# Rolling GpSimd's unrolled indirect gathers into loops with copied indices, in a graph-network and expert kernel

## The diff under test

All 104 groups and 32 chunks were straight-line code, with indices read in place. Now the groups are worked in pairs, and of the 52 pairs the middle 50 run in a loop of 25 turns with two pairs each; chunks 2 to 31 run in a loop of 15 turns with two chunks each. An indirect DMA in a loop needs its index column at a fixed address, so a copy on GpSimd brings the indices of a pair (16 columns) or of a chunk (32 columns) to one half of `g_idx` or `f_idx`, and GpSimd waits for this copy before it issues. The semaphores `gate_g` and `gate_f` and their waits are gone; `apart` stays ahead of each group and each chunk, except ahead of the second group of the first pair.

```diff
-        g_idx = sb("g_idx", [P, 1, ET], I32)
+        g_idx = sb("g_idx", [P, 2, 2 * ET], I32)
...
+        f_idx = sb("f_idx", [P, 2, CH], I32)
...
-        gate_g, gate_f = sem("gate_g"), sem("gate_f")
+        fidx_cp = sem("fidx_cp")
...
         def apart(eng, to=0):
 
             if eng.engine == nc.gpsimd.engine:
-                return eng.tensor_tensor(scrap[:, to:to + 1], ones[:, 0:1], ones[:, 0:1], ALU.mult)
-            return eng.memset(scrap[:, 1:2], 0.0)
+                eng.tensor_tensor(scrap[:, to:to + 1], ones[:, 0:1], ones[:, 0:1], ALU.mult)
+            else:
+                eng.memset(scrap[:, 1:2], 0.0)
...
-            def gather_group(g):
-
-                s = g % 2
-                if g >= 2:
-                    pool.wait_ge(mm_done, g - 1)
-                    pool.wait_ge(gate_g, g - 1)
-                apart(pool, 4 * s).then_inc(gate_g, 1)
-                for j in range(ET):
-                    pool.indirect_dma_start(out=g_ring[:, s, j, :], out_offset=None, in_=hp_tab,
-                                            in_offset=bass.IndirectOffsetOnAxis(ap=srcT[:, g, j:j + 1], axis=0)
-                                            ).then_inc(gath[s], 16)
+            def gather_pair(p, h, first):
+
+                for s in range(2):
+                    if not first:
+                        pool.wait_ge(mm_done, 2 * p + s - 1)
+                        if s == 1:
+                            apart(pool, 4)
+                    if s == 0:
+                        pool.tensor_copy(g_idx[:, h, :], srcT[:, bass.ds(2 * p, 2), :].rearrange("p a j -> p (a j)")
+                                         ).then_inc(idx_cp, 1)
+                        pool.wait_ge(idx_cp, p + 1)
+                        apart(pool)
+                    for j in range(ET):
+                        pool.indirect_dma_start(out=g_ring[:, s, j, :], out_offset=None, in_=hp_tab,
+                                                in_offset=bass.IndirectOffsetOnAxis(
+                                                    ap=g_idx[:, h, s * ET + j:s * ET + j + 1], axis=0)
+                                                ).then_inc(gath[s], 16)
...
-            for g in range(GG):
-                gather_group(g)
+            gather_pair(0, 0, True)
+            with pool.Fori(0, (GG // 2 - 2) // 2) as i:
+                for k in (1, 2):
+                    gather_pair(2 * i + k, k % 2, False)
+            gather_pair(GG // 2 - 1, 1, False)
...
             def gather_chunk(c, s):
-                if c >= 2:
-                    pool.wait_ge(gate_f, c - 1)
-                apart(pool, 4 * s).then_inc(gate_f, 1)
+                pool.tensor_copy(f_idx[:, s, :], s_src[:, bass.ds(c * CH, CH)]).then_inc(fidx_cp, 1)
+                pool.wait_ge(fidx_cp, c + 1)
+                apart(pool)
                 for j in range(CH):
                     pool.indirect_dma_start(out=rec_in[:, s, j, :], out_offset=None, in_=src_tab,
-                                            in_offset=bass.IndirectOffsetOnAxis(ap=s_src[:, c * CH + j:c * CH + j + 1], axis=0)
+                                            in_offset=bass.IndirectOffsetOnAxis(ap=f_idx[:, s, j:j + 1], axis=0)
                                             ).then_inc(fgath[s], 16)
 
-            pool.wait_ge(gate_g, GG)
             pool.wait_ge(tab_out, 32 * NG)
...
             chunks = pool.value_load(row_i[0:1, 0:1], min_val=2, max_val=NCH)
-            for c in range(2, NCH):
-                with pool.If(chunks > c):
-                    pool.wait_ge(in_free, c - 1)
-                    gather_chunk(c, c % 2)
+            with pool.Fori(1, NCH // 2) as i:
+                for s in range(2):
+                    with pool.If(chunks > 2 * i + s):
+                        pool.wait_ge(in_free, 2 * i + s - 1)
+                        gather_chunk(2 * i + s, s)
```

More of the change, by code:

```diff
@@ L265, in gnn_ffn @@
                                                                 sem("far_mm"), sem("far_add"), sem("agg_done"))
-        oh_rdy, mm_done, add_done = sem("oh_rdy"), sem("mm_done"), sem("add_done")
+        idx_cp, oh_rdy, mm_done, add_done = sem("idx_cp"), sem("oh_rdy"), sem("mm_done"), sem("add_done")
         gath = [sem(f"gath{i}") for i in range(2)]
```

## The program it belongs to

```python
def _L0_gnn_ref(x, edge_vals, Wp, bp, W1, b1, W2, b2, src, dst):
    h = jax.nn.relu(x @ Wp.T + bp)
    hp = h ** 2.0
    msgs = edge_vals[:, None] * hp[src]                      # gather 1
    agg = jax.ops.segment_sum(msgs, dst, num_segments=N) ** 0.5
    return h @ W1.T + b1 + agg @ W2.T + b2

def _forward(x, edge_index, ...):
    h = (x_flat @ W_gat).reshape(M, HEADS, NUM_EXPERTS)
    a_src, a_dst = (h * att_src).sum(-1), (h * att_dst).sum(-1)
    e = leaky_relu(a_src[src] + a_dst[dst], 0.2)             # gather 2: h[src], a_src[src]
    alpha = softmax of e over the edges of each dst
    agg = segment_sum(h[src] * alpha[:, :, None], dst) + b_gat
    scores = _layernorm(agg, ln_gamma, ln_beta).mean over heads
    topk_s, topk_i = top_k(scores, 2); w = softmax(topk_s)
    return sum over experts of gate * (gelu(x @ W1[e] + b1[e]) @ W2[e] + b2[e])

x = x + _L0_gnn_ref(_layernorm(x), edge_weight, ...)
x = x + _L0_ffn_ref(_layernorm(x)[None], ...)[0]
```

## Baseline

| | us |
|---|---|
| median of 3 runs | 2537.34 |
| lowest, highest | 2535.46, 2538.73 |
| the profiled execution: time, span | 2535.46, 2533.4 |
| TensorE, VectorE, ScalarE, GpSimd busy | 1433.3, 1170.6, 349.6, 1759.7 |
| GpSimd, L454, first and last start | 92.6, 1208.4 |
| GpSimd, L506, first and last start | 1340.0, 2353.2 |

### Its profile

One profiled execution on the slowest core, in us unless ns is written; L12 is line 12 of the kernel. 1 busy time (PEld: TensorE's weight loads), 2 busy tenths in 40 slices (PEclk: granted clock), 3 DMA queues, 4 the chain that ended last, 5 costly groups with the idle time before them and its releaser, 6 DMA issues.

```text
span 2533.4 us, 22971 instructions
## 1 busy us (share of the span) xinstructions
PE 1433.3 (57%) x6355; PEld 1022.4 (40%) x6355; DVE 1170.6 (46%) x3147; ACT 349.6 (14%) x531; POOL 1759.7 (69%) x1887
## 2 busy tenths in 40 slices
PE   4432443343444443333777999999957878776000
PEld 3332333333444442333544655665534544444000
DVE  7577566667889885222453121212212121211398
ACT  2100000000000000000342232323312221222000
POOL 1488777777777777777257777777777777777530
PEclk8755665566666665555898999999988989888555
DMA  7231111112222221121133222222222212222765
GB/s 214 62 89 46 48 49 47 48 50 56 55 54 55 60 52 44 51 52 51 45 77 107 52 52 45 51 45 51 45 51 51 45 22 45 51 45 52 205 229 209
DMA packets 144762, 174.63 MB, mean 69 GB/s; under 512 B 61166, under 2 KB 113656, under 8 KB 144563
## 3 DMA queue, kind: packets, MB, share of 16 engines
q0 software_dynamic: 55424, 65.19, 13.4%
q1 hardware_dynamic: 76327, 76.53, 9.7%
q10 hardware_dynamic: 12940, 32.09, 3.7%
HBM read 114.90 MB, written 59.31 MB: 69 GB/s over the span
## 4 chain that ended last, share of the span: by engine, by line
POOL 65%; issue 21%; DVE 5%; PE 5%; DMA 1%; SPq 1%; ACT 1%; DVEq 0%; POOLq 0%; ACTq 0%
POOL ring L454 33%; POOL big_h L506 30%; DVE big_x L1534 2%; POOL scrap L300 1%; PE ps L830 1%; PE ps L847 1%; PE ps L735 1%; PE ps L831 1%; SPq L318 1%; PE ps L841 1%; POOL big_h L527 0%; PE ps L725 0%; DMA big_h<-carry_tab 0%; POOL adst_edge L488 0%; ACT big_t L609 0%
## 5 line engine op out<-in xcount | busy, mean ns | idle before, releaser
L454 POOL DMA_INDIRECT ring<-hp_tab,g_cols x832 | 838.3, 1008 | 249.6 <-issue 246.6
L506 POOL DMA_INDIRECT big_h<-src_tab,s_src x800 | 769.0, 961 | 240.0 <-issue 240.0
L768 PE MATMUL ps<-ring 128*128 128x128 f32 x1664 | 382.6, 423 | 683.1 <-issue 482.6
L768 PEld LDWEIGHTS ps<-ring 128*128 128x128 f32 x1664 | 357.9, 327 | 704.3 <-issue 650.9
L885 PE MATMUL ps<-big_t,big_x 128*128 (+1 forms) x896 | 380.2, 581 | 145.0 <-ACT big_x L634 125.3
L897 PE MATMUL ps<-big_x 128*112 128x256 f32 x1792 | 440.5, 389 | 10.1 <-ACT big_x L634 10.1
L1366 DVE TENSOR_TENSOR big_h<-big_h 128x128 f32<-128x128 f32 x25 | 7.5, 300 | 794.7 <-DMA big_h<-src_tab,s_src 794.7
L897 PEld LDWEIGHTS ps<-big_x 128*112 128x112 f32 x1792 | 304.2, 177 | 104.5 <-issue 21.4
L885 PEld LDWEIGHTS ps<-big_t,big_x 128*128 128x128 f32 x896 | 178.1, 204 | 315.1 <-issue 219.4
L1044 DVE TENSOR_SCALAR ring<-iota_row,g_cols 128x128 f32<-128x128 f32 x832 | 226.2, 365 | 6.5 <-PE ps L735 3.4
L591 ACT ACTIVATE hp_sb<-big_h 128x896 f32 (+1 forms) x7 | 6.7, 955 | 1152.7 <-DVE scrap L1276 1129.1
(11 more groups left out here) (286 smaller groups left out, 1129.3 us busy)
## 6 DMA issues: line engine op xcount, KB each, us to landing
y_tab<-ring ACTq DMA_DIRECT2D x14, 1792.0 KB, 7.6
big_t<-y_tab SPq DMA_DIRECT2D x9, 2048.0 KB, 10.1
ring<-hp_tab,g_cols POOLq DMA_INDIRECT x832
big_h<-src_tab,s_src POOLq DMA_INDIRECT x800, 2.4
rec_tab<-big_h SPq DMA_DIRECT2D x25, 384.0 KB
big_x<-x SPq DMA_DIRECT2D x7, 896.0 KB, 11.4
x_tab<-big_x SPq DMA_DIRECT2D x7, 896.0 KB, 4.8
big_x<-x_tab SPq DMA_DIRECT2D x1, 6272.0 KB, 22.4
```

The source lines that it names most:

```text
L454: pool.indirect_dma_start(out=g_ring[:, s, j, :], out_offset=None, in_=hp_tab, in_offset=bass.IndirectOffsetOnAxis(ap=srcT[:, g, j:j + 1], ...
L506: pool.indirect_dma_start(out=rec_in[:, s, j, :], out_offset=None, in_=src_tab, in_offset=bass.IndirectOffsetOnAxis(ap=s_src[:, c * CH + j ...
L768: mm = nc.tensor.matmul(ps[:, s, 0:P], g_ring[:, s, j, :], oh_ring[:, s, j, :], start=(j == 0), stop=(j == ET - 1))
```

## A guess before measuring

GpSimd's indirect DMA issues were taken to set the pace in both stretches; 19 us for 52 pairs and 9 us for 25 chunks made +28 us, plus 4 us for loops: 2569 us, in 2548 to 2605 us 8 times in 10.

## Measured

Run time went up by 0.78%.

| | before | after |
|---|---|---|
| median, us | 2538.03 (2535.46 to 2542.77) | 2558.05 (2557.78 to 2559.41) |
| span of the profiled execution, us | 2533.4 | 2553.4 |
| first stretch, first to last issue start, us | 1115.8 | 1132.5 |
| second stretch, first to last issue start, us | 1013.3 | 1016.6 |

The ratio is 1.0078, 95% interval [1.0060, 1.0095]: slower by 20 us. In the traces, whose spans differ by the same 20.0 us, 16.6 us come in the first stretch and 3.4 us in the second. The rest of the program adds nothing in sum: the first issue starts 1.7 us later, the time between the stretches is 1.5 us shorter, the time after them 0.2 us shorter.

The account below looks back on a forecast made before the run.

Parts of the forecast that it names:

- The main cause: At group and chunk boundaries on GpSimd: an added index copy and the wait for it, 0.37 us per place, +28 us.
- GpSimd paces both stretches: In both changed stretches GpSimd's issues, 33% and 30% of the chain, set the pace; its gain or loss moves the end one for one.
- the copy costs as much as the one-column marker, 0.20 us: Ahead of the marker: an index copy of 16 or 32 columns should cost about what the marker does, 0.20 us.
- the wait adds 0.16 us behind the copy: Behind each index copy: a GpSimd instruction waiting for GpSimd's own result starts 0.16 us after it.
- 77 boundaries carry it, 52 in the first stretch and 25 in the second: The 0.37 us falls on each of 52 pairs, 19 us, and each of 25 chunks, 9 us.
- the loops add 4 us: Loops' own branches and register arithmetic, where the self-wait has drained the queue: 4 us added.
- the other side, a gain from short code: If straight-line code stretches issues beyond 0.94 us (53 us, first stretch), short loops return it: about 2516 us; faster had 0.08.
- they come from VectorE: First stretch: the 53 us excess over 832 issues was held to be contention with a busy VectorE, and to stay.

## Afterwards

### Why the prediction had the cause right and the size too high

The kernel before took 2538.0 us (median), the changed one 2558.05, 20 us more. The forecast was 2569 us, 32 us above the 2537 us that were known then, with 2548 to 2605 us as its range.

**The main cause** is the one that was forecast. GpSimd issues the gathers one after another and shows no wait for another engine beyond the 0.3 us that pass before every issue anyway; the index copy and the wait for it stand between two issues and push all later ones back. With the loops written out as straight-line code and the copies kept, the kernel took 2556.41 us, 1.0079 of the time before [1.0063, 1.0096]; with the loops kept and the copies left out it took 2532.57 us, a ratio of 0.9990 [0.9980, 1.0001]. With four copies for one, and the loops written out, it took 2619.79 us, a further 63.4 us: 0.27 us for each of 231 copies more, against 0.26 for each of the 77 that cost 20 us.

**That GpSimd paces both stretches**: right. The space between two issues at a boundary went from 0.37 to 0.63 us, the boundaries grew by 23.5 us in sum, and the span of the profiled execution grew by 20.0. The page's chain no longer shows this after the change: 21 spaces of 0.3 us within groups are put down to TensorE, and the chain leaves GpSimd there. With the loops written out the time is the same and GpSimd is back at 33% and 30% of the chain.

**That the copy costs as much as the one-column marker, 0.20 us**: right, 0.21 us for 16 columns and 0.22 for 32 (medians).

**That the wait adds 0.16 us behind the copy**: this is the term that was mis-sized. It adds 0.08 us. The 0.16 was the idle time behind an index-generating instruction of 0.12 us at the program's start, and an idle time belongs to the pair of instructions it was read from. Start to start, that pair is 1.67 - 1.38 = 0.29 us apart, and so are the copy and the marker behind it, 906.59 - 906.30 = 0.29 us. The forecast added the length of the marker, 0.20 us, to the idle time of the other pair, 0.16 us, and counted 0.37 us for each place. That the two pairs agree start to start is what these rows show; no run shows that any dependent pair would, and four copies in a row are 0.26 us apart. The kernel with four copies for one has 0.27 us for a copy with its wait by its time. Over the 77 places this term is 8 us of the 12 us by which the forecast was too high; the other 4 us are those of the loops, below.

The Trainium skill, "Perfetto Trace Analysis", section "Per-instruction lifecycle: what the profiler-reported window actually captures", says that semaphore waits and their propagation fall outside the profiled window. The trace agrees: the wait has no row here, and only the time from start to start holds it.

**That 77 boundaries carry it, 52 in the first stretch and 25 in the second**: right. An undisturbed boundary grew by 0.25 us in the first stretch and by 0.26 in the second; 52 and 25 of them are 19.5 us, against the 28 of the forecast. With the first stretch alone changed the kernel took 2551.75 us, about 15 us of the 20. One copy of each stretch stands ahead of the first issue. Between issues the measured growth in the first stretch was 17.2 us, more than 51 x 0.25 = 12.8, as some of its copies and markers last longer (the longest copy 1.26 us); 2.0 us of it came back in other spaces of that stretch.

**That the loops add 4 us**: wrong, they add nothing that can be measured. With the loops kept and the copies left out the upper end of the interval, 1.0001, is 0.3 us above the time before; with the copies kept, writing the loops out changed 2558.05 to 2556.41 us, inside the intervals. The reason is in the trace of the changed kernel, in the copy's line; the register arithmetic of that line is a row of its own:

```profile
L456 POOL COPY g_idx<-g_cols x52: 196/206/1264, 93.4 to 1207.2; 128x16 int32 x50, 128x16 int32<-128x16 int32 x2
L456 POOLq FUSED_REGOPS  x50: 46/52/52, 109.7 to 1182.1; - x50
```

The first of these 0.05 us register operations starts at 109.7 us and the copy it serves at 114.30; the last at 1182.1 for a copy at 1186.71. Both are 4.6 us ahead, with three issues still to start before the copy; none of the 50 is less than 4.5 us ahead. So the wait for the copy's completion did not drain the queue behind it in a way that left the loops' work exposed. The Trainium skill, "Perfetto Trace Analysis", section "Sequencer Loop", describes this order: the sequencer pushes an engine instruction into a queue and reads on, and the engine instruction waits there.

**That the other side, a gain from short code, would not come**: right. The issues of the first stretch took 838.8 us in straight-line code with copies and 839.7 us in loops, against 838.3 us before; the 53 us above 0.94 us each are not a matter of the code's form. That they come from VectorE was the forecast's guess, and the trace of the kernel before agrees: the 211 issues with no VectorE instruction beside them are 0.8 us too long in sum, and the 86 issues of more than 1.09 us, each beside one, 42 us. No run takes VectorE's work away.

**What stays open**: in the second stretch the boundaries grew by 6.3 us and the stretch by 3.4, as the issues there are 2.9 us shorter in sum, and 3.6 us with the loops written out, but not where the copies are absent from that stretch. The traces show which issues: those beside VectorE's 20 scans of a chunk. GpSimd and VectorE at the same chunk, before and after:

```profile
1712.88 3.99 DVE L1383 TENSOR_TENSOR_SCAN big_h<-big_h,run 128x32 f32<-128x32 f32 x20
1714.08 1.16 POOL L506 DMA_INDIRECT big_h<-src_tab,s_src  x1 [0.30 <-issue]
...
1731.47 4.02 DVE L1394 TENSOR_TENSOR_SCAN big_h<-big_h,run 128x32 f32<-128x32 f32 x20
1732.96 0.99 POOL L517 DMA_INDIRECT big_h<-src_tab,f_idx  x1 [0.30 <-issue]
```

In the kernel before, 25 issues of this stretch last more than 1.1 us, 20 of them mostly beside these scans; in the changed kernel it is 11 and 6. Where the copies are in this stretch the count is 11, 7 and 6 (one copy in loops, one copy and four copies in straight-line code), where they are not it is 25, 24 and 28 (the kernel before, the loops without copies, the first stretch alone changed). So it looks as if the copy gives back part of its price by where it moves the later issues. No run moves them without a copy, and why a scan stretches some issues and not others stays open. No run gathers in a loop by a moving index column either, so that a copy is needed at all is not shown here.

### What to carry to other kernels

Where one engine issues without a pause, each small instruction put between two issues costs about its whole time from start to start, times the number of places, however idle the other engines are (here 23.5 us of spaces, of which 20 us reached the end); loop branches and register arithmetic can be free at the same time, since they run ahead. Read the price of a dependent instruction start to start from one pair of rows, and never add the length from one pair to the idle time of another. When the chain of waits changes its look between two kernels, see whether the waits behind the new look are any longer than the spaces that were there before.

### What the runs showed of the hardware beyond that

An indirect DMA's issue on GpSimd lasts longer beside certain VectorE instructions. The timeline of the kernel before, GpSimd and VectorE:

```profile
962.76 0.94 POOL L454 DMA_INDIRECT ring<-hp_tab,g_cols  x1 [0.31 <-issue]
963.74 4.06 DVE L1222 TENSOR_TENSOR big_x<-big_x,big_t 128x1792 f32<-128x1792 f32 x2
964.01 2.56 POOL L454 DMA_INDIRECT ring<-hp_tab,g_cols  x1 [0.30 <-issue]
966.87 1.75 POOL L454 DMA_INDIRECT ring<-hp_tab,g_cols  x1 [0.30 <-issue]
968.64 0.20 POOL L300 TENSOR_TENSOR scrap<-ones 128x1 f32<-128x1 f32 x1
```

While VectorE adds two SBUF operands of 1792 columns, twice in 4.06 us, the issues take 2.56 and 1.75 us instead of 0.94. The same happens 12 us later, at 976.60 us, with 2.66 and 1.75 us; in the changed kernel the two pairs of issues lie some 16 us later, with 2.55 and 1.76, then 2.79 and 1.76 us. In the first stretch before, seven issues of more than 1.5 us stand beside these adds, and each ends 0.81 to 0.82 us after the end of one of them. Yet 158 issues overlap a VectorE instruction of 128x2048 bf16 that reads one operand from PSUM (`ps`, 2.3 us each), and none of these issues lasts more than 0.99 us. The Trainium skill, "SBUF — State Buffer", section "SBUF: two separate sides", says that VectorE and GpSimd share a port pair as an exclusive lock, which a VectorE instruction with two SBUF inputs takes against a GpSimd instruction that reads SBUF. The trace agrees with it for these adds and for the PSUM operand. Two inputs are not the only case: an issue of 1.72 us, which starts at 1011.14 us, has no such add beside it, but two bit operations of VectorE with one input of 128x1024 int32. No run here takes any of these instructions away.
